# First stage of a graph-rotation and slice-attention kernel: records written by ScalarE, a three-instruction compaction level, 16-bit flags

### Which function is being tuned?

```python
# x (6250, 256); 106250 edges sorted by dst; edge_weight = rotation angles
def gnn(x, rots, idx_i, idx_j):            # a scan over all edges
    mat = eye(256)
    for i, j, theta in zip(idx_i, idx_j, rots):
        ri, rj = mat[i], mat[j]            # rows beyond 255 are clamped on reading,
        mat[i] = cos(theta) * ri - sin(theta) * rj   # and writes to them are dropped
        mat[j] = sin(theta) * ri + cos(theta) * rj
    return x @ mat.T
x = x + gnn(layernorm(x), edge_weight, src, dst)
x = x + ffn(layernorm(x))
# ffn: slice_weights = softmax(((x @ W_x + b_x) @ W_slice + b_slice) / clip(temperature, 0.1, 5))
#      slice tokens, attention among them, back to the tokens, @ W_out + b_out
```

### What was edited?

On VectorE, index conversions fall away (comparisons read the 32-bit indices), the flags, counts and places are held in 16 bits, and a compaction level has three instructions in place of four: the mask is made by an AND and a left shift in one, and the selection is a minimum. ScalarE writes six of the eight record columns and the two helper arrays `alike` and `cap`. The temperature, the bias and `wxs` move behind the shift table on VectorE, behind the transposes of x on TensorE and ScalarE; ScalarE copies the bias. GpSimd clears `cont`.

```diff
-        cont = carve(HELD + 8 * STEPS, ROWS, STEPS + 1)
+        cont = carve(HELD + 8 * STEPS, ROWS, STEPS // 2 + 1).bitcast(I16)
+        alike, cap = (carve(HELD + k * STEPS + 1, ROWS, STEPS) for k in (9, 10))
+        single_flag, equal = (turns.bitcast(I16)[:, k * STEPS:(k + 1) * STEPS] for k in range(2))
         src_i, dst_i = sine.bitcast(I32), half_sine.bitcast(I32)
         record = carve(0, ROWS, STEPS, 2, 4)
-        valid = carve(TERMS * 4, ROWS, STEPS, 2)
-        count = carve(TERMS * 5, ROWS, TERMS)
-        place = carve(TERMS * 6, ROWS, TERMS)
-        assert TERMS * 7 <= HELD and 9 * STEPS + 1 + 3 * K2 * INNER <= HELD
-        shift_done = count.bitcast(I32)
+        flat_valid = carve(TERMS * 4, ROWS, TERMS // 2).bitcast(I16)
+        valid = flat_valid.rearrange("p (s t) -> p s t", t=2)
+        count = carve(TERMS * 5, ROWS, TERMS // 2).bitcast(I16)
+        place = carve(TERMS * 6, ROWS, TERMS // 2).bitcast(I16)
+        assert TERMS * 7 <= HELD and 11 * STEPS + 1 + 3 * K2 * INNER <= HELD and STEPS % 2 == 0
+        shift_done = carve(TERMS * 5, ROWS, TERMS).bitcast(I32)
...
+            pool.memset(cont[:, :], 0.0).then_inc(iotas, 1)
...
-            dve.wait_ge(iotas, 6)
+            dve.wait_ge(iotas, 5)
...
-            dve.tensor_copy(src_f[:, :], src_i[:, :])
-            link(dve.tensor_copy(dst_f[:, :], dst_i[:, :]))
-            dve.memset(cont[:, :], 0.0)
-            link(dve.tensor_tensor(differ[:, :], src_f[:, :], dst_f[:, :], ALU.not_equal))
-            link(dve.scalar_tensor_tensor(valid[:, :, 0], src_f[:, :], float(D), differ[:, :],
+            link(dve.tensor_tensor(differ[:, :], src_i[:, :], dst_i[:, :], ALU.not_equal))
+            dve.sem_inc(differ_ready, 1)
+            link(dve.scalar_tensor_tensor(valid[:, :, 0], src_i[:, :], float(D), differ[:, :],
                                           ALU.is_lt, ALU.mult))
-            link(dve.scalar_tensor_tensor(single[:, :], dst_f[:, :], float(D - 1), valid[:, :, 0],
+            dve.tensor_tensor(equal[:, 1:STEPS], dst_i[:, 1:STEPS], dst_i[:, 0:STEPS - 1], ALU.is_equal)
+            link(dve.scalar_tensor_tensor(single_flag[:, :], dst_i[:, :], float(D - 1), valid[:, :, 0],
                                           ALU.is_lt, ALU.is_gt))
-            link(dve.tensor_tensor(cont[:, 1:STEPS], dst_f[:, 1:STEPS], dst_f[:, 0:STEPS - 1], ALU.is_equal))
-            link(dve.tensor_tensor(cont[:, 1:STEPS], cont[:, 1:STEPS], single[:, 1:STEPS], ALU.mult))
-            link(dve.tensor_tensor(cont[:, 1:STEPS], cont[:, 1:STEPS], single[:, 0:STEPS - 1], ALU.mult))
-
-            link(dve.scalar_tensor_tensor(valid[:, :, 1], dst_f[:, :], float(D), cont[:, 1:STEPS + 1],
+            link(dve.tensor_tensor(equal[:, 1:STEPS], equal[:, 1:STEPS], single_flag[:, 1:STEPS], ALU.mult))
+            dve.wait_ge(iotas, 7)
+            link(dve.tensor_tensor(cont[:, 1:STEPS], equal[:, 1:STEPS], single_flag[:, 0:STEPS - 1], ALU.mult))
+
+            link(dve.scalar_tensor_tensor(valid[:, :, 1], dst_i[:, :], float(D), cont[:, 1:STEPS + 1],
                                           ALU.is_lt, ALU.is_gt))
-
-            flat_valid = valid[:, :, :].rearrange("p s t -> p (s t)")
+            dve.tensor_scalar(src_f[:, :], src_i[:, :], float(D - 1), None, ALU.min)
+            dve.tensor_scalar(dst_f[:, :], dst_i[:, :], float(D - 1), None, ALU.min).then_inc(limited, 1)
+
             link(dve.tensor_tensor_scan(count[:, :], flat_valid, flat_valid, 0.0, ALU.add, ALU.max))
             link(dve.tensor_copy(total_bc[:, :], count[:, TERMS - 1:TERMS].to_broadcast([ROWS, P])))
-            dve.tensor_copy(follows[:, :], follows[:, :]).then_inc(totals_ready, 1)
+            dve.sem_inc(totals_ready, 1)
             link(dve.tensor_tensor(count[:, :], place[:, :], count[:, :], ALU.subtract))
             link(dve.tensor_tensor(shift_d[:, :], count[:, :], flat_valid, ALU.mult))
...
-            dve.wait_ge(loaded, 16 * LOADS)
-            link(dve.tensor_scalar(temp_row[:, :], temp_row[:, :], 0.1, 5.0, ALU.max, ALU.min))
-            link(dve.reciprocal(temp_row[:, :], temp_row[:, :]))
-            dve.tensor_copy(temp_inv[:, :].rearrange("a (h g) -> a h g", g=G),
-                            temp_row[:, :].unsqueeze(2).to_broadcast([1, H, G])).then_inc(temp_ready, 1)
...
-            link(dve.tensor_scalar(src_f[:, :], src_f[:, :], float(D - 1), None, ALU.min))
-            link(dve.tensor_scalar(dst_f[:, :], dst_f[:, :], float(D - 1), None, ALU.min))
-            dve.tensor_copy(record[:, :, 0, 0], src_f[:, :])
-            dve.tensor_copy(record[:, :, 0, 1], dst_f[:, :])
-
-            dve.tensor_scalar(single[:, :], differ[:, :], float(1 - D), float(D - 1), ALU.mult, ALU.add)
-            link(dve.tensor_scalar(turns[:, :], differ[:, :], -1.0, 1.0, ALU.mult, ALU.add))
-            dve.tensor_tensor(record[:, :, 1, 1], src_f[:, :], single[:, :], ALU.max)
-            link(dve.scalar_tensor_tensor(record[:, :, 1, 0], valid[:, :, 0], float(D), dst_f[:, :],
-                                          ALU.mult, ALU.add))
-
-
+            dve.wait_ge(alike_ready, 2)
+            dve.tensor_tensor(record[:, :, 1, 1], src_f[:, :], cap[:, :], ALU.max)
+            dve.scalar_tensor_tensor(record[:, :, 1, 0], valid[:, :, 0], float(D), dst_f[:, :],
+                                     ALU.mult, ALU.add)
+
+
+
+
+            def shift(level):
+                by = 2 ** level
+
+                link(dve.tensor_scalar(moved[:, by:TERMS], shift_d[:, by:TERMS], by, 14 - level,
+                                       ALU.bitwise_and, ALU.logical_shift_left))
+                link(dve.tensor_tensor(moved[:, by:TERMS], moved[:, by:TERMS], shift_d[:, by:TERMS], ALU.min))
+                return dve.tensor_tensor(shift_d[:, 0:TERMS - by], shift_d[:, 0:TERMS - by],
+                                         moved[:, by:TERMS], ALU.max)
+
+
+            dve.wait_ge(sines, 2)
+            dve.scalar_tensor_tensor(differ[:, :], half_sine[:, :], -2.0, half_sine[:, :],
+                                     ALU.mult, ALU.mult).then_inc(versine_ready, 1)
+
+            link(dve.tensor_tensor(alike[:, :], alike[:, :], sine[:, :], ALU.mult))
+            dve.tensor_tensor(single[:, :], sine[:, :], alike[:, :], ALU.subtract)
+            link(dve.scalar_tensor_tensor(turns[:, :], differ[:, :], 1.0, alike[:, :], ALU.add, ALU.add))
+            link(dve.tensor_tensor(th[:, :], turns[:, :], cont[:, 0:STEPS], ALU.mult))
+            link(dve.tensor_tensor(half_sine[:, :], turns[:, :], th[:, :], ALU.subtract))
+            dve.tensor_tensor_scan(turns[:, :], th[:, :], half_sine[:, :], 0.0, ALU.mult, ALU.add).then_inc(merged, 1)
+            link(dve.tensor_tensor_scan(alike[:, :], th[:, :], single[:, :], 0.0, ALU.mult, ALU.add))
+            dve.sem_inc(merged, 1)
+            for level in range(SHIFTS):
+                link(shift(level))
+            dve.tensor_copy(shift_done[:, :], shift_d[:, :]).then_inc(shifts_ready, 1)
+
+
+            dve.wait_ge(loaded, 16 * LOADS)
+            link(dve.tensor_scalar(temp_row[:, :], temp_row[:, :], 0.1, 5.0, ALU.max, ALU.min))
+            link(dve.reciprocal(temp_row[:, :], temp_row[:, :]))
+            link(dve.tensor_copy(temp_inv[:, :].rearrange("a (h g) -> a h g", g=G),
+                                 temp_row[:, :].unsqueeze(2).to_broadcast([1, H, G])))
+            dve.sem_inc(temp_ready, 1)
...
             dve.wait_ge(products, 1)
-            dve.wait_ge(temp_bc_copied, 1)
-            for k in range(K2):
-                dve.tensor_tensor(wxs[:, k, :], wxs_ps[k][:, :], temp_inv_bc[:, :], ALU.mult)
             link(dve.tensor_tensor(bias_row[:, :].rearrange("a (h g) -> a h g", g=G),
                                    brow_ps[:, :].rearrange("a (h g) -> a h g", g=G),
                                    bs_row[:, :].unsqueeze(1).to_broadcast([1, H, G]), ALU.add))
             dve.tensor_tensor(bias_row[:, :], bias_row[:, :], temp_inv[:, :], ALU.mult).then_inc(bias_ready, 1)
-
-
-
-
-            def shift(level):
-                by = 2 ** level
-
-                link(dve.tensor_scalar(moved[:, :], shift_d[:, :], by, None, ALU.bitwise_and))
-                link(dve.tensor_scalar(moved[:, :], moved[:, :], -1.0 / by, None, ALU.mult))
-                link(dve.tensor_tensor(moved[:, :], moved[:, :], shift_d[:, :], ALU.bitwise_and))
-                return dve.tensor_tensor(shift_d[:, 0:TERMS - by], shift_d[:, 0:TERMS - by],
-                                         moved[:, by:TERMS], ALU.max)
-
-
-            link(shift(0))
-            dve.wait_ge(sines, 2)
-            dve.tensor_scalar(record[:, :, 0, 3], sine[:, :], -1.0, None, ALU.mult)
-
-            link(dve.tensor_tensor(turns[:, :], turns[:, :], sine[:, :], ALU.mult))
-            dve.tensor_tensor(sine[:, :], sine[:, :], turns[:, :], ALU.subtract)
-            link(dve.tensor_scalar(th[:, :], half_sine[:, :], -2.0, None, ALU.mult))
```

(57 more changed lines are left out.)

### What does the profiler show before the change?

One profiled execution on the slowest core, in us unless ns is written; L12 is line 12 of the kernel. 1 busy time (PEld: TensorE's weight loads), 2 busy tenths in 40 slices (PEclk: granted clock), 3 DMA queues, 4 the chain that ended last, 5 costly groups with the idle time before them and its releaser, 6 DMA issues. The chain is left out here.

```text
span 609.1 us, 8863 instructions
## 1 busy us (share of the span) xinstructions
PE 488.2 (80%) x1989; PEld 331.6 (54%) x1989; DVE 400.4 (66%) x1060; ACT 261.9 (43%) x850; POOL 255.7 (42%) x270
## 2 busy tenths in 40 slices
PE   0741902188699894699999999999999977999997
PEld 0421600066478772456556565656565545778886
DVE  6999995867655436677877877787778654222221
ACT  0210800155377550446454555555554535333332
POOL 2000004577877700254545455454546532990000
PEclk9985965579899996899999999999999998999999
DMA  9951501000010000000000000000000000122222
GB/s 275 266 101 54 171 0 56 1 4 3 3 3 4 3 1 0 2 0 2 0 0 0 0 0 0 0 0 0 0 0 0 1 1 1 56 70 74 75 75 71
DMA packets 12442, 20.86 MB, mean 34 GB/s; under 512 B 4140, under 2 KB 11030, under 8 KB 12170
## 3 DMA queue, kind: packets, MB, share of 16 engines
q1 hardware_dynamic: 9428, 20.42, 12.2%
q0 software_dynamic: 2464, 0.19, 1.4%
q10 hardware_dynamic: 528, 0.00, 0.0%
HBM read 9.91 MB, written 10.65 MB: 34 GB/s over the span
## 5 line engine op out<-in xcount | busy, mean ns | idle before, releaser
L1846 PE MATMUL logit_ps<-wxs,normed_t 128*125 128x512 f32 x200 | 91.9, 602 | 3.4 <-ACT normed_t L1805 3.4
L2079 PE MATMUL sum_ps<-q_sb,here 128*125 128x256 f32 x400 | 89.6, 385 | 2.6 <-ACT here L2059 1.7
L1862 PE MATMUL zt_ps<-weights,normed 125*128 125x512 f32 x200 | 90.0, 593 | 0.0
L2079 PEld LDWEIGHTS sum_ps<-q_sb,here 128*125 128x125 f32 x400 | 75.2, 190 | 17.0 <-issue 3.3
L1661 POOL TENSOR_TENSOR logits<-logits,top 125x512 f32<-125x512 f32 x50 | 52.1, 1042 | 44.3 <-DVE top L1733 44.3
L2093 DVE TENSOR_TENSOR done<-sum_ps,x_sb 125x256 f32<-125x256 f32 x50 | 21.2, 425 | 72.4 <-DMA out_x<-done 60.1
L1657 POOL TENSOR_TENSOR deviation<-deviation,minus_half 125x4 f32 (+1 forms) x26 | 26.2, 1008 | 100.1 <-DVE deviation L1716 100.1
L1846 PEld LDWEIGHTS logit_ps<-wxs,normed_t 128*125 128x125 f32 x200 | 37.9, 191 | 52.3 <-issue 51.4
L793 POOL DMA_INDIRECT light_raw<-term_table,light_i x48 | 58.5, 1219 | 14.6 <-issue 14.6
L1788 ACT ACTIVATE logits<-logits 125x512 f32<-125x512 f32 x50 | 31.5, 630 | 58.5 <-POOL logits L1661 58.5
L2059 ACT ACTIVATE here<-wt_sb 128x500 f32 x50 | 30.9, 620 | 58.0 <-PE sum_ps L2079 57.5
(11 more groups left out here) (347 smaller groups left out, 846.6 us busy)
## 6 DMA issues: line engine op xcount, KB each, us to landing
out_x<-done SPq DMA_DIRECT2D x50, 125.0 KB
x_sb<-in_x SPq DMA_DIRECT2D x1, 5600.0 KB
term_table<-wt_sb SPq DMA_DIRECT2D x1, 2975.0 KB
light_raw<-term_table,light_i POOLq DMA_INDIRECT x48, 2.6
d_table<-wt_sb SPq DMA_DIRECT2D x1, 743.8 KB
x_sb<-in_x SPq DMA_DIRECT2D x1, 650.0 KB
wt_sb<-in_L_ffn_W_x SPq DMA_DIRECT2D x1, 512.0 KB
wfx_sb<-in_L_ffn_W_fx SPq DMA_DIRECT2D x1, 512.0 KB
```

The lines of the kernel that those rows point to most:

```text
L1846: last = pe.matmul(logit_ps[j][:, :], normed2_t[:, j, k * TP:(k + 1) * TP], wxs[:, k, :], start=(k == 0), stop=(k == K2 - 1))
L1862: last = pe.matmul(zt_ps[k][:, :], normed2[:, m % SLOTS, j, k * P:(k + 1) * P], weights[:, j, :], start=False, stop=True, skip_group_check ...
L2079: last = pe.matmul(sum_ps[j][:, :], here[:, j, k, :], q_sb[:, k, :], start=(k == 0), stop=(k == PAIRS - 1))
```

### How long did it take before?

| what | before |
|---|---|
| time, median of three runs | 608.84 us |
| profiled execution: time / span | 610.92 / 609.1 us |
| granted TensorE clock, whole span | 0.919 |
| busy PE / VectorE / ScalarE / GpSimd | 488.2 / 400.4 / 261.9 / 255.7 us |
| first 95 us: busy PE / VectorE / ScalarE / GpSimd | 35.30 / 86.13 / 22.37 / 3.33 us |
| first 95 us: granted TensorE clock | 0.80 |

### What happened to the run time?

The edit saved 3.3% of the run time.

The changed kernel takes 587.34 us (median of four runs, 586.38 to 588.61); beside it the kernel before took 608.52 us. By the medians that is 21.2 us less. The ratio is 0.9673, with a 95% interval from 0.9641 to 0.9704: of 608.52 us, 18.0 to 21.8 us less.

The account below looks back on a forecast made before the run. VectorE was taken to bound the first stage: cuts of 23 us and perhaps 1 from an earlier start, against about 1 waiting for the sines and 2 of tail, net about 21, giving 588 us, range 583 to 595.

Parts of the forecast that it names:

- the main step: First stage: VectorE runs almost without a gap up to the shift table, so what it loses should leave the whole time.
- The sum of the cuts: VectorE, first stage: all instructions removed, shortened or moved behind the shift table, together 23 us less.
- The eleven compaction levels: VectorE: dropping the 0.60 us scaling in each level saves 6.6 us, operands shrinking with the level about 1.5 more.
- The record columns and helper arrays: VectorE to ScalarE: six columns at about 0.8 us save 5 us; the helpers' operations fall within another item of about 4.
- the 16-bit flags, counts and places: VectorE: position and shift products fall from 1.93 to 1.04 us, two flag products likewise; 2.7 us saved.
- The index conversions and the memset: VectorE: two conversions and a memset, with two masks and a scaling, vanish or go to ScalarE; about 4 us together.
- VectorE's wait for the sines: First stage: VectorE waits about 1 us, since ScalarE can't begin the sines before its weight copies are done.
- The tail behind the table: After the last level: two one-row matmuls, two ScalarE copies and small divisions in series beside the store; about 2 us more.
- The earlier start: Start of the first stage: beginning earlier gives perhaps 1 us.
- Some 16 us earlier: PE's 18 us of transposing x starts some 16 us earlier, ends before the last level and stays off the path.
- Moving the temperature, the bias and the weight product behind the table: VectorE: takes 1.3 us for the weight product and about 2 for the small ones from ahead of the shift table.
- The opposite case: Compaction levels: odd-offset mask, minimum and 16-bit flags lose fast rates, giving back some 25 us; time 613 us.

### Why was the prediction right in its time, and where its steps missed?

The forecast was 588 us and the kernel takes 587.34, because the main step held: in the first stage VectorE runs one serial chain up to the shift table that the next stage reads, and what comes off this chain comes off the time. From the first instruction on the edges' indices to the widening of the finished table (its copy into 32 bits, ahead of the store), the chain fell from 83.63 to 61.51 us, 22.12 us. That is the main cause of the 21.2 us: after a longer tail behind the table, 1.72 us, the next stage starts 20.35 us sooner.

- The sum of the cuts was given as 23 us. The chain fell by 22.12 with a new wait of 0.83 us in it: 22.95. The eleven compaction levels, forecast at 8.1, gave 8.6: with the old level alone put back, the levels took 36.73 us in place of 28.11, and the kernel 596.27 us. The record columns and helper arrays gave 4.3 us at the stage's end (592.18 us with them alone put back on VectorE), the 16-bit flags, counts and places 1.7 (589.88 us with 32 bits; the trace shows it, the spread of the times does not separate it). The index conversions and the memset took 2.04 us in the trace before; no run puts them back.
- VectorE's wait for the sines that ScalarE computes was forecast as about 1 us; it was 0.83. The tail behind the table was forecast 2 us longer; it was 1.72 (7.73 against 6.01).
- The earlier start, "perhaps 1 us", missed. VectorE was released 1.5 us sooner, but the work on the indices began at 7.55 us where it had begun at 7.50. GpSimd's iota of 1.55 us and its clearing of `cont` of 0.88 then ran beside VectorE's first instructions, and two of them took 1.36 us in place of 0.28 and 0.79 in place of 0.23. With both moved out of the way they took 0.29 and 0.23, and the time was 587.32 us: the gain went into waiting for the indices (0.95 us) and for the sines (1.28 us in place of 0.83).
- "Some 16 us earlier" for the transposes of x missed as well: they began 11.6 us earlier, because they waited for x itself until 46.6 us, 4 us behind the records. That they stay off the path held: the last copy ended at 64.9 us, and when the columns were put back on VectorE the end moved by 4.29 us though the transposes began no later (45.77 us).
- Moving the temperature, the bias and the weight product behind the table was priced by its own length, 3.3 us less on the chain against 2 us more in the tail. That misses that the price depends on the other cuts. With this work alone put back in front, VectorE reached it before TensorE had the products, and waited 4.51 us in one profiled execution and 2.02 in another, and the next stage started 5.16 and 2.69 us later; the kernel took 589.0 and 589.25 us, which the spread of the runs does not separate from the changed kernel's.
- The opposite case, in which the new level and the flags lose VectorE's fast rates, did not come: 1699 elements of 16 bits, operands starting one element off, took 606 ns for the two-operation mask and 1046 for the minimum; the old level's mask and AND, of 1700 elements from an even start, took 602 and 1044. The Trainium skill's page "Vector Engine (DVE) Microarchitecture Reference", section "5.1 Performance modes — why throughput varies by op and dtype", says that 4-byte alignment makes no difference to these modes; the trace agrees, with 1046 ns against 1044.

At the start of the next stage the gain is 20.35 us (22.95 off the chain, less 0.05 for the start, 0.83 for the sines and 1.72 for the tail) where 21 were forecast. That the time came out at 587.34 us, on the other side of 588, is luck as far as the terms go: the profiled pair differs by 1.95 us more behind the first stage. The code there is the same but for the type of one operand, and the one instruction that reads it took 1.02 us in both. The profiled executions of the changed kernel and of its variants, with this code in common, differ behind the first stage by up to 2.3 us among themselves (507.95 to 510.28 us), so the 1.95 us is within that spread, and its cause stays open.

### What carries over to other kernels?

When one engine runs a stage as a serial chain, count what leaves the chain, also when the engine that takes it over needs twice the time for it; then look for the next thing that the shortened chain runs into, here the sines, the landing of x and TensorE's products. Work whose inputs come late can be worth moving behind such a chain for the wait that it would bring, beyond its own length; the profiles here show that wait, at 2.02 and 4.51 us, and the times do not settle what it costs. An earlier start is worth only what the first wait behind it leaves.

### What did the runs show of the hardware?

In these traces GpSimd's iota held up an instruction of VectorE with one input tensor until it ended: the building of `ident` began at 2.87 us and ended at 4.23, just behind the iota (2.60 to 4.15 us), and took 0.29 us without it. GpSimd's memset did the same to the next one: `ident_bf` took 0.79 us in place of 0.23 and ended at 5.05, just behind the memset (4.09 to 4.97 us). With flags, counts and places in 32 bits, `ident` ended only behind both, after 2.10 us. The Trainium skill's page "SBUF — State Buffer", section "Who interferes with whom", has GpSimd and VectorE's two-port forms take one port pair as a lock for a whole instruction, so that the later one blocks until the first ends; the trace agrees, with 1.36 us against 0.29. The same iota, begun later, ran beside VectorE's flag instructions, which read two tensors, and left the first of them at 1.13 us, which it also takes without the iota.

ScalarE's copy of 850 elements into every eighth word took 1.76 us, its sine of 850 elements into consecutive words 0.89; VectorE's copy into the same column, in the kernel before, took 0.93.
